# A recurrent unit's tail moved ahead of the next unit, and features split into two fp32r parts, in the dense stage of a graph network

**Trace summary.** How to read it: one execution, slowest core, us unless ns; L and a number is a source line. 1 busy time by engine, 2 the same in 40 slices (tenths; PEclk the granted TensorE clock), 3 DMA queues, 4 the chain that set the end, 5 groups by cost and what they waited for, 6 DMA issues and landing times. The chain is left out here.

```text
span 2696.3 us, 36503 instructions
## 1 busy us (share of the span) xinstructions
PE 2251.5 (84%) x7534; PEld 1230.1 (46%) x7534; DVE 1810.9 (67%) x3162; ACT 1360.2 (50%) x2429; POOL 1666.9 (62%) x1678
## 2 busy tenths in 40 slices
PE   6999999999999999999935555549996998688886
PEld 2444444444444444444423333326663665454544
DVE  4666565666666566566537777759995998566664
ACT  5766676776677677667612322215452444122222
POOL 3335665565666556565267777747765774666775
PEclk9999999999999999999966666669998999888888
DMA  3445554444434444444234434412221222111211
GB/s 118 128 120 114 110 130 121 119 129 118 123 116 132 119 121 127 119 124 118 89 88 115 117 109 114 114 44 54 56 54 37 61 56 51 41 43 47 50 48 43
DMA packets 263787, 251.74 MB, mean 93 GB/s; under 512 B 67112, under 2 KB 203329, under 8 KB 263738
## 3 DMA queue, kind: packets, MB, share of 16 engines
q1 hardware_dynamic: 203490, 206.22, 27.1%
q0 software_dynamic: 59200, 44.60, 7.6%
q10 hardware_dynamic: 1048, 0.40, 0.1%
HBM read 84.79 MB, written 166.80 MB: 93 GB/s over the span
## 5 line engine op out<-in xcount | busy, mean ns | idle before, releaser
L1439 PE MATMUL bank<-arena,Whh 128*128 128x500 f32 x1800 | 862.7, 600 | 46.4 <-DVE arena L981 29.8
L730 POOL TENSOR_TENSOR arena<-arena 128x500 f32<-128x500 f32 x300 | 373.4, 1245 | 484.1 <-ACT arena L1239 480.7
L1439 PEld LDWEIGHTS bank<-arena,Whh 128*128 128x128 f32 x1800 | 304.0, 191 | 430.6 <-DVE arena L981 243.2
L824 POOL DMA_INDIRECT work<-h_rows,row_stage x300 | 399.3, 1331 | 139.8 <-POOL row_stage L821 69.9
L966 DVE SCALAR_TENSOR_TENSOR bank<-bank,bias_h,arena 128x500 f32<-128x500 f32 x300 | 224.1, 747 | 334.4 <-PE bank L1439 294.3
L777 POOL DMA_INDIRECT arena<-h_rows,row_stage x200 | 255.5, 1278 | 94.4 <-issue 48.5
L1545 PE MATMUL bank<-work,Wet 128*128 128x500 f32 x600 | 274.4, 602 | 24.5 <-DVE work L1112 24.5
L1234 ACT ACTIVATE arena<-bank,bias_g 128x500 f32<-128x500 f32 x300 | 203.8, 679 | 144.1 <-PE bank L1439 144.1
L977 DVE SCALAR_TENSOR_TENSOR bank<-arena,bank 128x500 f32<-128x500 f32 x300 | 202.9, 676 | 40.4 <-ACT bank L1220 38.0
L1413 PEld LDWEIGHTS bank<-ident,arena 128*125 128x125 f32 x1200 | 174.4, 188 | 117.9 <-issue 116.6
L1239 ACT ACTIVATE arena<-bank,bias_g 128x500 f32<-128x500 f32 x300 | 204.4, 681 | 37.6 <-PE bank L1439 33.2
(11 more groups left out here) (183 smaller groups left out, 4106.3 us busy)
## 6 DMA issues: line engine op xcount, KB each, us to landing
h_rows<-arena SPq DMA_DIRECT2D x100, 448.0 KB
h_rows<-arena SPq DMA_DIRECT2D x200, 224.0 KB
arena<-in_x SPq DMA_DIRECT2D x100, 224.0 KB
out<-arena SPq DMA_DIRECT2D x100, 224.0 KB
h_rows<-work SPq DMA_DIRECT2D x75, 224.0 KB
work<-slot_type SPq DMA_DIRECT2D x25, 250.0 KB, 4.2
work<-slot_dst SPq DMA_DIRECT2D x24, 250.5 KB, 3.5
h_rows<-zero_rows SPq DMA_DIRECT2D x25, 224.0 KB
```

Source lines behind the costliest of these rows:

```text
L730: p.tensor_tensor(Keep[:, l % 2, :], Zg[:, l % 2, :], Fd[:, par * LANES + l, :] if s == 0 else Hd[:, l, :], ALU.mult).then_inc(d_keep, 1)
L824: p.indirect_dma_start(HG[:, b, j * D:(j + 1) * D], None, h_rows[t], bass.IndirectOffsetOnAxis(ap=row_stage[:, b, 0, j:j + 1], axis=0),).t ...
L1439: m.matmul(banks[3 * b + k][:, 0:T], Whh[:, k, :], state, start=True, stop=True).then_inc(d_mm, 1)
```

**Starting point.**

| what | value |
|---|---|
| time, median of 3 runs | 2696.99 us (2695.57 to 2699.24) |
| the profiled execution, its span | 2698.1 us, 2696.3 us |
| TensorE busy | 2251.5 us (84%) |
| VectorE busy | 1810.9 us (67%) |
| ScalarE busy | 1360.2 us (50%) |
| GpSimd busy | 1666.9 us (62%) |
| mean granted TensorE clock | 0.912 of full speed |
| recurrent products of the dense stage (L1439), 1800 passes | mean 600 ns |
| z*h on GpSimd (L730), 300 | mean 1245 ns |

**Reference program.**

```python
h = jnp.maximum(_layernorm(x), 0.0)
x = x + attention(h, edges)
h = features = jnp.maximum(_layernorm(x), 0.0)
for _ in range(3):
    a = segment_sum(message(h)[src], dst)
    gi, gh = a @ W_ih.T + b_ih, h @ W_hh.T + b_hh
    r = sigmoid(ir + hr); z = sigmoid(iz + hz)
    n = tanh(in_ + r * hn)
    h = (1 - z) * n + z * h
gate = sigmoid(concat([h, features]) @ i_w.T + i_b)
x = x + gate * (h @ j_w.T + j_b)
```

**Patch.** A unit's tanh follows its own two sigmoids on ScalarE, and its product and state follow its own first VectorE operation, ahead of the next unit. ScalarE writes the features twice, once rounded to fp32r; VectorE subtracts to get the rest as a second fp32r part. At step 0 and in the readout, each fp32 product of the features becomes three fp32r ones (high by high, weight rest by high, high by feature rest). States of steps 1 and 2 stay fp32. The fp32 weights Whh move into the arena; the parts take their room.

```diff
+            Wi_part = sb("Wi_part", [128, 2, D], part)
+        with nc.sbuf_tensor("parts", [128, 4 * LANES, T], part) as parts:
+            Fh, Fl = parts[:, 0:2 * LANES, :], parts[:, 2 * LANES:4 * LANES, :]
...
@@ VectorE: group
-                finish_unit(g, par, STEPS - 1, LANES - 1)
+                        finish_unit(g, par, s, l)
+                        if s == 2 and l == 3 and not last:
+                            feature_low(g + 1, 1 - par, 0)
                 for l in range(LANES):
...
                     if l >= 1:
                         residual(g, par, l - 1)
+                    if l < 3 and not last:
+                        feature_low(g + 1, 1 - par, l + 1)
@@ VectorE: dense_unit
-                if q >= 1:
-                    finish_unit(g, par, (q - 1) // LANES, (q - 1) % LANES)
+            def feature_low(g, par, l):
+                lane_no = par * LANES + l
+                dve.wait_ge(d_feat, lane(g, l))
+                v.tensor_tensor(Fl[:, lane_no, :], Fd[:, lane_no, :], Fh[:, lane_no, :],
+                                ALU.subtract).then_inc(d_feat_low, 1)
@@ ScalarE: feature_copy
                 act.wait_ge(d_x_turned, lane(g, l))
+                a.activation(Fh[:, par * LANES + l, :], banks[6][:, 0:T], ACT.Relu).then_inc(d_feat_high, 1)
                 a.activation(Fd[:, par * LANES + l, :], banks[6][:, 0:T], ACT.Relu).then_inc(d_feat, 1)
@@ ScalarE: dense_unit and group
-                if q >= 1:
-                    tanh_of(g, (q - 1) // LANES, (q - 1) % LANES)
+                tanh_of(g, s, l)
...
-                tanh_of(g, STEPS - 1, LANES - 1)
@@ TensorE: group
-                            m.matmul(banks[3 * b + k][:, 0:T], Whh[:, k, :], state, start=True, stop=True).then_inc(d_mm, 1)
+                            if s:
+                                m.matmul(out_bank, Whh[:, k, :], Hd[:, l, :], start=True, stop=True).then_inc(d_mm, 1)
+                            else:
+                                m.matmul(out_bank, Whh_part[:, 0, k, :], high, start=True, stop=False)
+                                m.matmul(out_bank, Whh_part[:, 1, k, :], high, start=False, stop=False)
+                                if k == 0:
+                                    pe.wait_ge(d_feat_low, lane(g, l))
+                                m.matmul(out_bank, Whh_part[:, 0, k, :], low, start=False, stop=True).then_inc(d_mm, 1)
...
-                    m.matmul(banks[3 * b][:, 0:T], Wi[:, 1, :], Fd[:, par * LANES + l, :], start=False, stop=True).then_inc(d_mm, 1)
+                    m.matmul(banks[3 * b][:, 0:T], Wi_part[:, 0, :], high, start=False, stop=False)
+                    m.matmul(banks[3 * b][:, 0:T], Wi_part[:, 1, :], high, start=False, stop=False)
+                    m.matmul(banks[3 * b][:, 0:T], Wi_part[:, 0, :], low, start=False, stop=True).then_inc(d_mm, 1)
```

More of the change, by code:

```diff
@@ L108, in gnn_kernel @@
         Whh_part = sb("Whh_part", [128, 2, 3, D], part)
-        Whh = sb("Whh", [128, 3, D])
+        Wi_part = sb("Wi_part", [128, 2, D], part)
         bias_i = sb("bias_i", [128, 3])
@@ L192, in gnn_kernel @@
         XO = carve(P, 2, J * D)
+        Whh = carve(128, 3, D)
         stats = sb("stats", [P, LANES, J, 6])
@@ L296, in gnn_kernel @@
         d_feat = sem("d_feat")
+        d_feat_high = sem("d_feat_high")
+        d_feat_low = sem("d_feat_low")
         parts_ready = sem("parts_ready")
@@ L900, in _ @@
             for whole, high, low in ((Wih[:, :, :], Wih_part[:, 0, :, :], Wih_part[:, 1, :, :]),
-                                     (Whh[:, :, :], Whh_part[:, 0, :, :], Whh_part[:, 1, :, :])):
+                                     (Whh[:, :, :], Whh_part[:, 0, :, :], Whh_part[:, 1, :, :]),
+                                     (Wi[:, 1, :], Wi_part[:, 0, :], Wi_part[:, 1, :])):
                 chain(v.tensor_copy(high, whole))
@@ L981, in finish_unit @@
                 v.tensor_tensor(Hd[:, l, :], Keep[:, b, :], n_bank, ALU.subtract).then_inc(d_h, 1)
+            def feature_low(g, par, l):
[3 more added lines that the diff above has]
+                                ALU.subtract).then_inc(d_feat_low, 1)
+            for l in range(LANES):
+                feature_low(0, 0, l)
             chain(v.tensor_copy(bet_part[:, 0, :], bet12[:]))
@@ L1420, in group @@
                         b = l % 2
-                        state = Hd[:, l, :] if s else Fd[:, par * LANES + l, :]
                         if s == 0:
-                            pe.wait_ge(d_feat, lane(g, l))
+                            pe.wait_ge(d_feat_high, lane(g, l))
+                            high, low = Fh[:, par * LANES + l, :], Fl[:, par * LANES + l, :]
                         else:
@@ L1438, in group @@
                                 need(pe, from_readout, g * LANES + (l - 1))
-                            m.matmul(banks[3 * b + k][:, 0:T], Whh[:, k, :], state, start=True, stop=True).then_inc(d_mm, 1)
+                            out_bank = banks[3 * b + k][:, 0:T]
+                            if s:
[6 more added lines that the diff above has]
+                                m.matmul(out_bank, Whh_part[:, 0, k, :], low, start=False, stop=True).then_inc(d_mm, 1)
                         if q == 0 and not (isinstance(g, int) and g == 0):
```

**Outcome.** Slower: a run takes 4.6% more time than it did.

| kernel | time, median | range | ratio to before, 95% interval |
|---|---|---|---|
| before | 2698.11 us (4 runs) | 2695.57 to 2702.71 | |
| after | 2823.91 us (4 runs) | 2821.80 to 2826.35 | 1.0465 (1.0446 to 1.0483) |

What follows compares the result with a forecast made beforehand. TensorE was taken to set the pace before, the serial order after. 27 + 14 + 15 + 2 to 3 gave about 58 us a group instead of 52, some 5 us times 25, or +130 us: 2815 us, 2720 to 2910.

Steps and rivals of the forecast that it cites:

- the state waits, about 3 us, for z*h behind the moments: Unit 7: GpSimd's moments, about 5 us in all, delay its product z*h, so its state waits about 3 us.
- TensorE sets the pace: Dense stage before: TensorE, busy 190 of 200 us, sets the pace; a group takes about 52 us.
- 3.7 us in the four units with statistics: Steps 0 and 1, VectorE: serial units take 2.9 us, the four with statistics 3.7, instead of 3.3.
- the 27 of the sum: Eight units of steps 0 and 1 cost 27 us a group, what they cost before.
- step 2: some 4.1 us a unit, because normalizing no longer overlaps: Step 2: ScalarE's normalizing (1.64 us) no longer overlaps the next unit's first operation; some 4.1 us a unit.
- The readout: Readout: added feature copies and subtractions stretch it to perhaps 15 us a group.
- the sum of 58 us: Per group, 27 + 14 + 15 + 2 to 3 make about 58 us instead of 52.
- its last line: End of the sum: some 5 us a group times 25, or +130 us.
- The split: Per group, 16 fp32 products become 48 fp32r ones of about 0.21 us; TensorE drops from about 49 to 46 us.
- The forecast's other side: Dense stage: VectorE's and ScalarE's chains fit under TensorE, 6 us a group saved, about 2550 us; faster 0.13.

Runs made afterwards that it cites:

- the split alone: The changed kernel with the old order put back for all units, features still sent to TensorE as two fp32r parts: 2683.72 us, ratio 0.9948 to before.
- the order alone: The changed kernel with fp32 products of the features put back, without rounded copy and subtraction, new serial order kept: 2783.73 us, ratio 1.0321 to before.

**Why the prediction was right, and which of its terms were wrong.**

**The main cause.** It was forecast that the change makes the kernel slower, 2815 us (2720 to 2910); it takes 2823.91, against 2698.11 before. The cause is that the new order ties every unit to its own tail (tanh, product, state), so that VectorE waits in each group for GpSimd's z*h of unit 7, which stands behind the moments of the next group (3.11 us), and that TensorE pauses behind it and then runs at half clock. With the moments left out (all groups then use the mean and deviation of the first) the changed kernel took 2705.51 us, 118 of the 126 us less; the same cut in the kernel before changed nothing (2694.57 us, ratio 0.9991, 0.9981 to 1.0001). Of the 5.1 us a group that this gave back, 3.07 are the wait itself; the other 2 went with it, as the clock stayed up in step 2 of every group and in the readout of some more.

**The step "the state waits, about 3 us, for z*h behind the moments"** held: the profile of after shows 3.11 us. The prediction put it last, as an addition to a longer serial chain. It is the largest single loss.

**The step "TensorE sets the pace" was wrong in its weight.** With the split alone, which takes work from TensorE and leaves the order, units 1 to 3 still start 3.26 to 3.36 us apart and TensorE waits 0.86 us for a state (0.54 before); the kernel took 2683.72 us, 15 less than the kernel before as it ran beside it. In the order before, the unit's 3.3 us come from a loop: third product, VectorE's first operation, then the state of the unit before, which the next third product waits for. That the loop is what sets it is argued from the rows; the wait is measured.

**The step "3.7 us in the four units with statistics" was wrong.** It was read as if the statistics stood behind the state. The diff puts the tail behind them, so they run in the wait for the tanh, and a unit takes 2.85 us with or without. Without the wait at unit 7 the first eight units take 23.7 us (12.23 + 11.46) and not the 27 of the sum: the serial order gains 2.7 us a group there against 26.4 before.

**The step "step 2: some 4.1 us a unit, because normalizing no longer overlaps"** held: 4.07 us at units 8 and 9 with the moments left out or the pauses filled, against 3.32 before. Over units 8 to 10 that is 13.28 against 10.53 us, 2.75 lost, which eats the 2.7 gained. So even without the moments the order brings nothing, and the kernel stands at 2705.51 us. That ScalarE's own list makes that loss is read from the timeline, where the next unit's sigmoid stands behind 1.64 us of normalizing; no run moved the normalizing.

**The readout** was put at 15 us, as stretched by the added copies. By the same measure it was 15.89 before, and 17.25 after; with TensorE's pauses filled it is 15.84, so the stretch of after is a matter of the clock and not of the time that the added work itself takes on ScalarE and VectorE. That work has a part in the fall, though: with the order moved and no split, TensorE's pause there is 1.40 us instead of 2.04, and the clock is 1.00 in all 22 groups compared, against one in after. Without the moments it is 1.00 in 12 of them.

**The clock was not in the sum.** Filling three of TensorE's pauses a group with five idle products brought the granted clock of 600 to 800 us from 0.92 to 1.00 and the time from 2823.91 to 2771.78 us: 52 us, partly the same microseconds as the moments'. This term and the statistics' error had opposite signs (about 2.7 us a group left out, 3.3 us too much), so the sum of 58 us met the measured 58.50 by more luck than its parts deserved. Nor does its last line follow from the 52 us it names: 58 less 52 is 6 us, which times 25 is 150 and not 130; the 5 us it took fit the 52.82 that a group measures before.

**The split** was forecast to take 3 us of TensorE's work per group. Three fp32r products cost 0.69 us of pace (three starts, 0.23 us apart, where 0.21 was estimated) for 0.84, so 16 products save 2.4 us. Under the old order 0.6 us of that reach the group; under the new one the split costs 40 us (2823.91 against 2783.73 for the order alone), with a clock of 0.92 against 0.96 in 600 to 800 us.

**The forecast's other side**, that the chains fit under TensorE and 6 us a group are saved, came true in a small part: with the new order for units 0 to 6 and the old one from unit 7 on, the first eight units took 23.9 us instead of 26.4 and a group 51.92 instead of 52.82; the kernel took 2668.32 us, 28 less than before beside it.

The Trainium skill, page "TensorE: Matmul & The Clock Gate", section "Architectural detail: the array is 16× 32×32, not 1× 128×128", says that ScalarE's and VectorE's queues are strict first-in, first-out. The trace agrees: unit 8's first operation on VectorE starts 0.59 us after unit 7's state that had waited 3.11 us, though its own first sigmoid had ended at 822.21 and its last product at 822.39, over 3 us earlier.

**What to carry to other kernels.**

A tail that stands one unit behind gives a slower helper slack: here the kernel before had GpSimd's late product ready 0.80 us before the state that reads it, and the changed kernel waited 3.11 us for it. Before a tail is moved up, look on each engine for the irregular work between units (here 5 us of moments on GpSimd, 1.64 us of normalizing on ScalarE) and ask who will wait for it. In this kernel the new order paid in the units ahead of that work and not behind it, as the 2668.32 us of the mixed order show. And once TensorE, which had been busy, is made to pause, read its clock as well as its idle time: 52 us of the loss came back when it was given idle work.

**What the runs showed of the hardware.**

TensorE, busy 190 of 200 us at a granted clock of 1.00 before, fell to half speed in step 2 of each of the 22 groups compared of after: in the group shown six fp32 passes took 5.20 us behind pauses of 1.25 and 2.27 us, and 2.68 us a unit later. In the readout of lane 1 it did so in 21 of the 22 groups behind a pause of 2.04 us. The length of that pause alone does not decide it: without the moments the same 2.04 us were followed by a fall in 10 of 22 groups. With idle products in these pauses the six passes took 2.68 us.

The Trainium skill, page "TensorE: Matmul & The Clock Gate", section "Part 1: The HAM clock gate", gives TensorE's clock two levels, 1.2 and 2.4 GHz, the lower one for an idle array. The trace agrees: the granted clock is 0.50 over the slow passes and 1.00 over the others, and 5.20 over 2.68 is 1.94.
